# Later loads, smaller filler steps, two banks of head sums through ScalarE, and the last layer's head product in halves

### What is the reference?

```python
# Fourier operator, 64 images of 64 x 64, 32 channels, 12 x 12 x 2 modes, L = 4 layers
h = conv1x1(concat(x, grid), p_w, p_b)
for i in range(L):
    x1 = fourier_layer(h, fw[i])              # rfft2, mode weights, irfft2
    x1 = relu(conv1x1(x1, w1_w[i], w1_b[i]))
    h = h + conv1x1(x1, w2_w[i], w2_b[i])
h = conv1x1(relu(conv1x1(h, q1_w, q1_b)), q2_w, q2_b)
# then, on the 64 x 64 result of each image as 64 tokens of 64 values:
#   retention with rotary positions, 8 experts (top 2, gelu), causal relu attention, 8 experts (top 2, gelu)
```

### Which lines change?

The pack `rest` is split in two (`rest`, `head`). SyncE starts the mode weights of layer 0 once ScalarE's three small loads have landed, and those of layer 1, the head's images and what follows once the first unit of layer 0 has been multiplied. A unit's head product becomes three steps of eight matmuls, and these are placed anew: two at the end of the layer itself, one in each of the three groups of `lift`, and the rest in other numbers than before; in layer 0 the multiplications by zeros have other numbers too (15 before, 13 after, of these 3 inside `lift`). ScalarE copies the head sums of two of the four banks, ahead of its first relu of a layer, and GpSimd adds them. VectorE waits for the packs behind its copies of the mode products. The last layer's head product is done in eight halves: five in the loop, three behind the last unit.

```diff
@@ -49,9 +49,9 @@
 ROWS = {"dc_s": (1, KSLAB), "dc_y": (1, 128), "bias_rows": (1, 2 * L * C)}
-REST = {"w2_r": (128, 3 * C), "w1_bd": (128, L * 64),
-        "q1a": (33, 128), "p0": (33, 1), "p12": (33, 3), "bias_s": (32, 5), "grid_l": (3, 256), "grid_r": (3, S),
-        "w2_c": (32, L * C), "q1_t": (32, MID), "odd_even": (32, 128), "own_pair": (32, OP), "quad_rows": (32, 128), "own_quad": (32, OG), "eye": (128, Y16), "eye_head": (128, Y32), "q2s": (128, 1), "q2b": (128, 1)}
+REST = {"w2_r": (128, 3 * C), "w1_bd": (128, L * 64), "eye": (128, Y16), "eye_head": (128, Y32), "q2s": (128, 1), "q2b": (128, 1)}
+HEAD = {"q1a": (33, 128), "p0": (33, 1), "p12": (33, 3), "bias_s": (32, 5), "grid_l": (3, 256), "grid_r": (3, S),
+        "w2_c": (32, L * C), "q1_t": (32, MID), "odd_even": (32, 128), "own_pair": (32, OP), "quad_rows": (32, 128), "own_quad": (32, OG)}
 HALF = {"inv_x_h": (128, 128), "inv_x_l": (128, 128), "inv_y_h": (128, 256), "inv_y_l": (128, 256),
...
@@ -367,16 +367,20 @@
+                sp.wait_ge(ld_lift, 48)
                 for g in range(KYG):
                     load_modes(0, g)
-                sp.dma_start(t.pack["rest"][:], d["rest"]).then_inc(ld_rest, 16)
+                for n in ("rest", "head"):
+                    sp.dma_start(t.pack[n][:], d[n]).then_inc(ld_rest, 16)
                 sp.dma_start(t.pack["half"][:], d["half"]).then_inc(ld_half, 16)
+                sp.wait_ge(u_ps, 2)
+                for g in range(KYG):
+                    load_modes(1, g)
                 for h in range(2):
...
                         sp.dma_start(t.acc[at:at + Y16].rearrange("p h n -> p (h n)"), d["x_head"][Y16 * h:Y16 * h + Y16]).then_inc(ld_img, 16)
-                for g in range(KYG):
-                    load_modes(1, g)
                 sp.dma_start(t.pack["token"][:], d["token"]).then_inc(ld_token, 16)
...
@@ -431,10 +435,16 @@
+                def head_share(l):
+                    for h in range(2):
+                        pool.wait_ge(q_act, 2 * (l - 1) + h + 1)
+                        P.tensor_tensor(t.sums[:, 2 + h], t.sums[:, 2 + h], t.crossed[:, h], ALU.add).then_inc(sum_rdy, 1)
                 def head_fold():
-                    pool.wait_ge(q_out, YQ * (L - 1))
-                    pool.wait_ge(s_add, L * KYG)
+                    pool.wait_ge(q_out, 2 * (L - 1))
+                    pool.wait_ge(sum_rdy, 2 * (L - 2))
                     P.tensor_copy(t.crossed[0:64], t.sums[64:128, 0:2]).then_inc(fold_step, 1)
@@ -465,6 +475,7 @@
                 q_split(2)
+                head_share(2)
                 g_split(2)
@@ -492,6 +503,7 @@
+                head_share(L - 1)
                 head_fold()
...
@@ -625,10 +637,23 @@
+                shares = [iter([(n, step) for n in range(OG) for step in range(3)]) for _ in range(L)]
+                def fill(l, count, first=0):
+                    if l == 0:
+                        keep_warm(first, START_Q[1])
+                    else:
+                        for _ in range(count):
+                            q_product(l - 1, *next(shares[l]))
                 def lift(l):
-                    for g, a in ((0, 0), (0, 1), (1, 0), (1, 1), (2, 0), (2, 1)):
-                        lift_part(l, g, a)
+                    for g in range(KYG):
+                        for a in range(2):
+                            lift_part(l, g, a)
+                            if a == 0:
+                                fill(l, 1, 1)
@@ -711,7 +736,7 @@
-                        pe.wait_ge(q_out, YQ * (l - 1) + 2)
+                        pe.wait_ge(q_out, 2 * l)
                     if l == L - 1 and n == 0:
@@ -738,7 +763,7 @@
-                        pe.wait_ge(q_out, YQ * (l - 1) + 3 + n)
+                        pe.wait_ge(q_act, 2 * (l - 1) + 1 + n)
                     for i in range(2):
@@ -749,38 +774,38 @@
-                def q_product(l, n):
-                    if n == 0:
+                def q_product(l, n, step):
+                    if n + step == 0:
                         pe.wait_ge(q_rdy, 2 * l + 2)
                         pe.wait_ge(r_low, 2 * (l * OG + OG - 1))
-                    if n == OG - 1:
+                    if n == OG - 1 and step == 0:
                         pe.wait_ge(r_low, 2 * (l + 1) * OG)
+                    a, b = ((0, 0), (0, 1), (1, 0))[step]
+                    for y in range(YQ):
+                        own = slice(32 * y, 32 * y + 32)
+                        for i in range(2):
+                            last = mm(q_banks(l)[y][64 * i:64 * i + 64], t.q[b][own, l % 2, 2 * n + i].rearrange("p m y -> p (m y)"), t.r[a][own, n, i],
+                                      start=(n == 0 and step == 0), stop=(n == OG - 1 and step == 2))
+                    if step == 2:
+                        last.then_inc(q_ps, 1)
+                def q_product_last(p, i):
+                    at = 2 * ((L - 1) * OG + 2 * p + 1) + i + 1
+                    final = p == OG // 2 - 1
+                    if p + i == 0:
+                        pe.wait_ge(q_rdy, 2 * L)
+                        pe.wait_ge(q_act, 2 * (L - 1))
+                    pe.wait_ge(r_high if final else r_low, at)
                     for step, (a, b) in enumerate(((0, 0), (0, 1), (1, 0))):
-                        for y in range(YQ):
-                            own = slice(32 * y, 32 * y + 32)
-                            for i in range(2):
-                                last = mm(q_banks(l)[y][64 * i:64 * i + 64], t.q[b][own, l % 2, 2 * n + i].rearrange("p m y -> p (m y)"), t.r[a][own, n, i],
-                                          start=(n == 0 and step == 0), stop=(n == OG - 1 and step == 2))
-                    last.then_inc(q_ps, 1)
-                def q_product_last(p):
-                    at = 2 * ((L - 1) * OG + 2 * p)
-                    final = p == OG // 2 - 1
-                    if p == 0:
-                        pe.wait_ge(q_rdy, 2 * L)
-                        pe.wait_ge(q_out, YQ * (L - 1))
-                    pe.wait_ge(r_high if final else r_low, at + 4)
-                    for i in range(2):
-                        for step, (a, b) in enumerate(((0, 0), (0, 1), (1, 0))):
-                            if final and a == 1:
-                                pe.wait_ge(r_low, at + 2 + i + 1)
-                            for r in range(2):
-                                own = slice(64 * r, 64 * r + 64)
-                                for j in range(2):
-                                    last = mm(QB[r][64 * j:64 * j + 64], t.q_last[b][own, 2 * p + i].rearrange("p m y -> p (m y)"), t.r[a][own, 2 * p + j, i],
-                                              start=(p + i + step == 0), stop=(final and i == 1 and step == 2))
+                        if final and a == 1:
+                            pe.wait_ge(r_low, at)
+                        for r in range(2):
+                            own = slice(64 * r, 64 * r + 64)
+                            for j in range(2):
+                                last = mm(QB[r][64 * j:64 * j + 64], t.q_last[b][own, 2 * p + i].rearrange("p m y -> p (m y)"), t.r[a][own, 2 * p + j, i],
+                                          start=(p + i + step == 0), stop=(final and i == 1 and step == 2))
                     last.then_inc(q_ps, 1)
@@ -797,56 +822,48 @@
-                    share = iter(range(OG))
-                    def fill(count, first=0):
-                        for _ in range(count if l > 0 else first):
-                            if l > 0:
-                                q_product(l - 1, next(share))
-                            else:
-                                keep_warm(WARM_FILL, START_Q[1])
                     if l > 0:
-                        fill(2)
+                        fill(l, 3)
                         for g in range(KYG):
...
                     lift(l)
-                    fill(1, 1)
+                    fill(l, 1, 1)
                     for g in range(KYG):
...
                         to_channels(l, 2, k)
-                    fill(1)
                     if l == 0:
                         head_weights()
-                        keep_warm(WARM_SECOND, START_Q[1])
+                    fill(l, 3, 1)
                     for q in range(PAIRS):
                         if q == 2:
-                            fill(1)
+                            fill(l, 2, 2)
                         w1_mix(l, q)
...
                         head_spread()
-                    fill(1, 5)
+                    fill(l, 4, 3)
                     if l == 0:
...
                         head_grid()
-                    fill(2, 6)
+                    fill(l, 6, 3)
                     for n in range(OG):
...
                             g_product(l, n - 1)
-                        if n >= 2 and n % 2 == 0 and l == L - 1:
-                            q_product_last(n // 2 - 1)
+                        if n >= 3 and l == L - 1:
```

(38 more changed lines are left out.)

### What does the profiler show before the change?

The page is one execution under the profiler, slowest core; times in us unless marked ns, Lnnn a source line. Parts: engine busy times, 40 slices in busy tenths (PEclk is TensorE's granted clock), DMA queues, the critical chain, the costliest instruction groups (busy, mean ns, idle before and its releaser), DMA issues.

```text
span 269.9 us, 8758 instructions; the slowest of 8 cores (259.5 to 269.9 us)
## 1 busy us (share of the span) xinstructions
PE 242.9 (90%) x3873; PEld 163.4 (61%) x3873; DVE 156.0 (58%) x371; ACT 115.3 (43%) x221; POOL 95.8 (35%) x96
## 2 busy tenths in 40 slices
PE   8596999999899999999999999899989688999892
PEld 4385774556598546578874657697534255465461
DVE  6151422875533498725338874625696577778684
ACT  2151322875433368626336773533456350641230
POOL 6000034363039024601600660079949024172312
PEclk9895956999889999999999999799999997999998
DMA  6999900000036000000340000000000000000000
GB/s 123 314 255 368 324 36 1 2 4 2 5 112 243 2 2 2 4 2 2 113 199 2 2 5 2 5 0 5 0 2 2 0 2 0 0 4 0 0 2 19
DMA packets 3579, 14.66 MB, mean 54 GB/s; under 512 B 985, under 2 KB 1174, under 8 KB 3414
## 3 DMA queue, kind: packets, MB, share of 16 engines
q1 hardware_dynamic: 3456, 14.01, 16.3%
q10 hardware_dynamic: 86, 0.09, 0.1%
HBM read 13.97 MB, written 0.13 MB: 52 GB/s over the span
## 4 chain that ended last, share of the span: by engine, by line
PE 76%; DVE 11%; ACT 4%; issue 3%; DMA 3%; POOL 1%; ACTq 0%; DVEq 0%
DVE r_l L1167 4%; PE banks_a L730 4%; PE banks_b L730 4%; PE banks_c L730 4%; PE banks_b L652 3%; PE banks_d L730 3%; PE banks_a L652 3%; PE banks_d L652 3%; PE banks_c L652 3%; DMA pack_rows<-in_rows 3%; PE banks_b L550 3%; PE banks_d L550 2%; PE banks_b L782 2%; ACT r_h L1022 2%; PE banks_b L763 2%
## 5 line engine op out<-in xcount | busy, mean ns | idle before, releaser
L430 POOL CAST gs_h<-mode_products 128x384 f16<-128x384 f32 x18 | 9.0, 502 | 47.2 <-ACT mode_products L1032 47.2
L410 POOL TENSOR_TENSOR q_full<-pack_rest,q_w_spread 128x1024 f32<-128x1024 f32 x3 | 6.0, 1996 | 47.0 <-ACT q_w_spread L1013 33.4
L432 POOL TENSOR_TENSOR gs_l<-mode_products,gs_h 128x384 f16<-128x384 f32 x18 | 18.0, 998 | 1.4
L999 ACT ACTIVATE s_block_diagonal<-s_spectrum 32x384 f32<-32x384 f32 x24 | 12.9, 536 | 12.1 <-DVE s_spectrum L1105 6.3
L550 PE MATMUL banks_b<-zeros 128*128 128x512 f16 x54 | 14.8, 403 | 0.0
L1167 DVE SCALAR_TENSOR_TENSOR r_l<-banks_b,r_h 128x512 f16<-128x512 f32 x16 | 10.3, 685 | 7.0 <-ACT r_h L1022 7.0
L1167 DVE SCALAR_TENSOR_TENSOR r_l<-banks_a,r_h 128x512 f16<-128x512 f32 x16 | 10.3, 685 | 6.4 <-ACT r_h L1022 6.2
L500 POOL TENSOR_TENSOR s_block_diagonal<-s_block_diagonal,minus_half 128x2 f32<-128x2 f32 x8 | 5.6, 694 | 22.5 <-DVE s_block_diagonal L1217 22.4
L1022 ACT ACTIVATE r_h<-banks_a 128x512 f16<-128x512 f32 x16 | 8.7, 594 | 10.5 <-PE banks_a L730 10.4
L1049 ACT ACTIVATE s_block_diagonal<-banks_c 64x256 f16<-64x256 f32 x8 | 2.9, 376 | 22.5 <-PE banks_c L870 22.4
L1022 ACT ACTIVATE r_h<-banks_b 128x512 f16<-128x512 f32 x16 | 8.7, 594 | 8.1 <-PE banks_b L730 8.1
(11 more groups left out here) (394 smaller groups left out, 741.9 us busy)
## 6 DMA issues: line engine op xcount, KB each, us to landing
mode_weights<-in_w_modes SPq DMA_DIRECT2D x12, 768.0 KB, 9.2
mode_weights<-in_split SPq DMA_DIRECT2D x1, 2024.0 KB, 7.5
pack_rest<-in_rest SPq DMA_DIRECT2D x1, 635.5 KB, 14.2
head_acc<-in_x_head SPq DMA_DIRECT2D x8, 64.0 KB, 11.0
pack_half<-in_half SPq DMA_DIRECT2D x1, 312.0 KB, 14.1
pack_token<-in_token SPq DMA_DIRECT2D x1, 298.0 KB, 16.0
pack_last<-in_last SPq DMA_DIRECT2D x1, 256.0 KB, 16.2
pack_fwd<-in_fwd SPq DMA_DIRECT2D x1, 160.0 KB, 2.6
```

Source lines behind the costliest of these rows:

```text
L410: P.tensor_tensor(t.q_full[:], c["eye"][:, None, None, :].broadcast_to((128, OP, MID, Y16)), t.a_rep[:, :, l, :, None].broadcast_to((128, ...
L430: P.tensor_copy(y_spectrum(t, 0, n), t.g_full[n % 2]).then_inc(gp_high, 1)
L432: P.tensor_tensor(y_spectrum(t, 1, n), t.g_full[n % 2], y_spectrum(t, 0, n), ALU.subtract).then_inc(gp_low, 1)
L999: A(placed(t, g, k), spread(t, g, k), cp).then_inc(bd_act, 1)
```

### What were the times without the change?

| | |
|---|---|
| time, median of 3 runs | 270.17 us (268.16 to 270.77) |
| the profiled execution's own time | 271.73 us |
| its span, slowest core | 269.9 us (cores 259.5 to 269.9 us) |
| TensorE busy | 242.9 us (90%) |
| VectorE, ScalarE, GpSimd busy | 58%, 43%, 35% |
| TensorE's share of the chain that ended last | 76% |
| DMA | 14.66 MB, over 90% busy in slices 2 to 5 of 40 |

### What did the forecast say?

TensorE, busy for 90% of the span, was taken to bound the kernel; 2.0 + 1.3 + 2.0 + 1.5 + 1.0 + 2.0 = 9.8 us saved gave 260.5 us, 256 to 265.5 in 8 of 10 cases.

### Faster or slower?

Change in run time: -4.5%.

The changed kernel takes 258.5 us (median of 4 runs, 256.15 to 265.54) against 270.37 us of the kernel before (4 runs, 268.16 to 270.77): a ratio of 0.9548 between the undisturbed runs, 95% interval 0.9458 to 0.9638. The prediction was 260.5 us.

The account below looks back on a forecast made before the run.

Parts of the forecast that it names:

- The zeros: Layer 0: three fillers fewer ahead of the first unit, two elsewhere on balance; 5 x 0.46 = 2.3 us, counted as 2.0.
- case for no gain: Late mode weights move the stop (2.5 + 2.5), dropped fillers keep the clock low (about 3): 268.5 us; within 1% 0.09.
- The late loads: Start: layer 0's lift no longer waits 2.6 us for a 1.9 KB pack; less new fillers in the lift, counted 2.0 us.
- The stop in the mix: Layer 0's mix: 2.5 us stop without a semaphore wait, read as instructions late behind loads; half counted, 1.3 us.
- Layers 1 to 3: Head-product steps fill the lift's waits, about 0.5 us a layer, 1.5 in all; VectorE's head sums no longer hold TensorE, 1.0.
- The last layer: Half head product covers 1.2 us of waiting for the last relu, less loop work waits for VectorE: 2.0 us.
- Start and stop: Two terms: the lift's wait for the pack in layer 0, 2.0 us, and the stop inside its mix, 1.3 us.

### Why the time came out near the forecast, and what it is made of

**The main cause, and the largest part, is TensorE's clock in layer 0.** Before, its granted clock fell to half (1.2 GHz) on six of eight cores among or just behind the four products with the first 1x1 weights, and stayed there for 6.8 to 10.2 us. From the first of these products to the first unit these six cores took 11.8 to 13.4 us, the other two 8.9 us. The change puts two multiplications by zeros into the middle of these products; the clock stays at 2.4 GHz there on all cores, and every core takes 7.9 us. Added alone to the kernel before, these two took every core's time from there to the first unit to 9.0 us (the median was 12.05), with no fall on any core, and the kernel from 270.5 to 266.5 us (ratio 0.9871, interval 0.9789 to 0.9954); so 3.0 us are theirs at this place, and the other 1.0 us is within the interval. Of the 11.9 us won in all, the two whole layers 1 and 2 give 2.8 and the last layer's units another 2.8. Taken out of the changed kernel, they cost 8.3 us (258.5 to 266.82 us, the latter one undisturbed execution), with the fall on every core.

They take 0.6 us themselves and fill a wait of 0.39 us for VectorE. Whether they hold the clock because that wait is gone, or because they are other matmuls than the f32 products around them, no run tells. Nor do they rule the fall out: over the eight profiled executions of this case it came on 26 of 32 cores without the two and on 1 of 32 with them.

They are worth more where fewer fillers stand behind them. In the changed kernel with all the old numbers of zeros (5 and 6 further on, none among the products), the clock fell on five cores and was back at full by 42 us; with the new 3 and 3 and without the two it stayed low until 48 us or later on seven cores. So the part that removes zeros pays only together with the part that adds two.

**The zeros: the step that was mis-sized.** The forecast counted 2.0 us for five matmuls left out, at 0.46 us each. That 0.46 was itself the fallen clock; at full clock one takes 0.27. The trace before had both prices, as three zeros ahead of the lift show on the same core:

```profile
6.96 0.82 PE L550 MATMUL banks_d<-zeros 128*128 128x512 f16 x3
```

On the two cores that had no fall before, the time from the first 1x1 product to the first unit went from 8.9 to 7.9 us: 1.0 us for the zeros left out there. Two more left out ahead of it are 0.5 us at 0.27 each, an estimate, so the term was some 1.5 us. The whole stretch from the first mix to the first unit fell by 5.2 us (26.1 to 20.9). The forecast had the clock only in its case for no gain: dropped fillers leave it low and cost 3 us (it read this off the sixth and seventh slices of the page, and called them 5 and 6). This was real, and larger, as the run without the two zeros shows, but the change had moved fillers to the one place that mattered, and the forecast added up numbers of fillers without looking at where they stood.

**The late loads: 2.0 forecast for the start, 0.5 to 0.7 us found.** The wait of 2.6 us for the small pack ahead of the lift is gone, but the lift began only 0.5 us earlier on the median core (10.2 to 9.65 us). The wait was 1.7 to 2.6 us on four cores, whose sixteen matmuls ahead of it took 1.5 us; on the other four these took 2.5 to 2.7 us and hid most of it (1.1 us left at most). After the change they take 2.7 us on six cores, and the two with 1.5 us begin the lift at 7.3 and 7.4 us. The forecast took one core's wait for that of all. With the old order of loads in the changed kernel the stretch from the first mix to the first unit took 22.7 us instead of 20.9, and the next one 28.2 instead of 29.0; in all, the mix of layer 1 began 1.5 us later (65.3 against 63.7 us). With the new order in the kernel before, the time did not fall (ratio 1.0048, interval 1.0004 to 1.0091): the clock fell all the same, and on six cores the mix waited 0.6 to 4.2 us for VectorE, whose copies there still stood behind its wait for a pack that now came later.

**The stop in the mix: 1.3 forecast, about half a microsecond found.** TensorE stops in the mix of layer 0 where no semaphore is waited for, and the forecast took this for instructions that arrive late behind the loads, to be halved. Summed over the cores, gaps of 0.5 us or more in that mix fell from 10.1 to 6.2 us, a mean of 1.3 to 0.8. This is not clear of the spread: with the kernel before and the two zeros alone, which come behind this mix, the sum was 3.8 us. The stop begins 4.8 us behind the first matmul of the mix on all five cores that have it after the change, and at 4.7 to 4.9 us on all eight (15.3 us in sum) with the old order of loads, so it belongs to a place in the program. That instructions arrive late there is argued from this and was not tested. The profile counts 31 packets and 0.51 MB on its first instruction queue, some 16 KB each. The Trainium skill ("Runtime: NRT & Kernel Launch", Instruction fetch mechanics) says that an engine's instructions are refilled in 16 KiB blocks by DMA, which agrees with that size. It also calls the cost of this mostly hidden; if the stop is such a refill, the trace disagrees, with up to 2.6 us before the change.

**Layers 1 to 3: 2.5 forecast, 1.3 and 1.5 us found in the two whole layers.** The lift's waits for itself and the waits for head sums are gone from the list of waits. No run put the steps or the head sums alone back; this rests on the two traces. Loads and zeros are ruled out: from the mix of layer 1 to that of layer 2 the median core took 47.5 to 47.6 us in every variant of the changed kernel, and 48.9 to 49.4 us in both variants of the kernel before. A little came back: `d_product` now waits 0.4 us for VectorE in two layers, having three steps of filler ahead of it instead of six.

**The last layer: 2.0 forecast, 1.9 us found.** With whole head products put back, the stretch from the last layer's first unit to the product that ends the head took 22.67 us instead of 20.78, and 23.61 before. This step held, in mechanism and size.

That the sum came out near (9.8 us forecast, 11.9 found) is partly luck. Start and stop were counted too high (3.3 us forecast, some 1.2 found), and so were the zeros left out (2.0 against some 1.5), and this made up for most of the 3.0 us of clock that stood in no term.

### What carries over to other kernels?

A filler can be worth what it does to the clock, not its own time: look for a stretch of small matmuls with waits that is followed by slower ones, put one there, and see whether the clock holds; two of 0.3 us each were worth 3.0 us there. When matmuls of one shape have different durations in one trace (0.46 and 0.27 us here), read the granted clock by stretches on every core before pricing any of them. And a wait on the profiled core is a term of the sum only if the other cores have it too.

### What did the hardware show beyond that?

The clock fell among or behind f32 products with no gap over 0.4 us among them, where the profile has TensorE busy for 2.61 of 3 us. On one core with the two zeros in place (in the changed kernel with whole head products, an execution of 265.47 us) it fell without any gap of 0.15 us among these products, and stayed at half for 23.9 us; this core took 263.7 us, the other seven 252.0 to 256.6 us:

```profile
24.00:27.00 3.00, 3.00 (x42) 1.00 0.03 5
27.00:30.00 3.00, 3.00 (x24) 0.59 0.00 0
30.00:33.00 3.00, 3.00 (x19) 0.50 0.00 0
```

The Trainium skill ("Trainium Kernel Development and Optimization", Performance Expectations) calls matmul busy time a bad metric for how close a kernel is to its peak, because matmuls are pipelined. The traces agree that it is a bad one: at half clock the same view gives 3.00 us of 3.

A fallen clock can outlast dense work: without the two zeros it stayed at 0.50 from 33 us to 48 us or later, with TensorE's busy time at 3.00 us of 3 in each of these stretches, on seven of the eight cores. That is one execution (273.31 us).

Moved loads move their cost: on the slowest core after, a stop of 0.9 us came among the units of layer 0, where layer 1's weights now land, and the stretch of these units won only 0.4 us. With the old order of loads in the changed kernel it took 28.2 us on every core, against 28.4 to 31.5 us with the new one.
